# Mixture-of-experts gates spread to all partitions by DMA through DRAM instead of by a TensorE product

## The diff under test

Each chunk's gates are copied once to gateT (8 x 256, float32), stored by GpSimd's queue to a DRAM tensor gate_rows, and each expert's row is read back from there to all 128 partitions (128 KB written to SBUF for each of 16 rows) into one buffer, gate_row, once VectorE has multiplied with the row before. These transfers go in the queue of the weight loads, at the units named by GATE_ROW_UNIT; the first row of a chunk also waits for the store to land. VectorE reads gate_row in SBUF where it read PSUM. The product, its waits, the clearing of gateT and the low part of the gates are gone. Apart from that, the unused elementwise output of ScalarE's row sums, copy_out, becomes uint8 instead of bfloat16.

```diff
--- before.py
+++ after.py
@@ -7,6 +7,7 @@
 F32R = mybir.dt.float32r
 BF16 = mybir.dt.bfloat16
 I32 = mybir.dt.int32
+U8 = mybir.dt.uint8
 ALU = mybir.AluOpType
 ACT = mybir.ActivationFunctionType
 AX = mybir.AxisListType
@@ -153,10 +154,19 @@
 
 
         ADD_SLOT = {unit_of(c, "c", q, 1) + 2 + ((c, q) == (NCH - 1, E - 2)): (c, q) for c in range(NCH) for q in range(E) if (c, q) != (NCH - 1, E - 1)}
-        GATE_SLOT = {unit_of(c, "c", q, (c, q) != (NCH - 1, E - 1)): (c, q) for c in range(NCH) for q in range(E)}
+
 
         def gate_at(c):
             return unit_of(c, "g", 0, 0)
+
+        ADDED_AT = {e: at for at, e in ADD_SLOT.items()}
+
+        def gate_row_unit(c, q):
+
+            at = ADDED_AT[(c, q - 1)] if q else gate_at(c) + 2 * H + 5
+            return at + 1 + RAW + AHEAD
+
+        GATE_ROW_UNIT = {gate_row_unit(c, q): (c, q) for c in range(NCH) for q in range(E)}
 
         GATE_LOGITS, GATE_COPY, GATE_PICK, GATE_NORM, GATE_TURN = (
             {gate_at(c) + n: c for c in range(NCH)} for n in (2 * H, 2 * H + 1, 2 * H + 2, 2 * H + 3, 2 * H + 4))
@@ -184,7 +194,7 @@
         x_in = xring[:, :, :, :, 0:DM]
         aw_bc = sb("aw_bc", [P, DM])
         prod_out = sb("prod_out", [P, 2, DM], BF16)
-        copy_out = sb("copy_out", [P, 2, DM], BF16)
+        copy_out = sb("copy_out", [P, 2, DM], U8)
         score = sb("score", [P, 2, ROUND_TILES])
         rowsum = sb("rowsum", [P, 2, ROUND_TILES])
         penalty = sb("penalty", [P, ROUND_TILES])
@@ -224,7 +234,9 @@
         gsum = sb("gsum", [P, CB])
         grec = sb("grec", [P, CB])
         gate = sb("gate", [P, CB, E])
-        gateT = sb("gateT", [P, CHUNK], F32R)
+        gateT = sb("gateT", [E, CHUNK])
+        gate_row = sb("gate_row", [P, CHUNK])
+        gate_rows = nc.dram_tensor("gate_rows", [NCH, E, CHUNK], F32, kind="Internal").ap()
         osel = sb("osel", [P, 2, H, 2])
         ol = sb("ol", [P, CB, 2])
         omax = sb("omax", [P, CB])
@@ -257,7 +269,6 @@
         logit_ps = turn_ps[:, CHUNK:2 * CHUNK]
 
         out_ps = [feat_ps[:, b, 0:2 * H] for b in range(CB)]
-        gate_bc = turn_ps[:, 0:CHUNK]
 
         aw_loaded = sem("aw_loaded")
         ones_row_set = sem("ones_row_set")
@@ -316,9 +327,9 @@
         gexp_ready = sem("gexp_ready")
         gate_ready = sem("gate_ready")
         gate_turned = sem("gate_turned")
-        gateT_hi_ready = sem("gateT_hi_ready")
         gateT_ready = sem("gateT_ready")
-        gate_bc_ready = sem("gate_bc_ready")
+        gate_row_loaded = sem("gate_row_loaded")
+        gates_stored = sem("gates_stored")
         gated_ready = sem("gated_ready")
         rep_zeroed = sem("rep_zeroed")
         rep_added = sem("rep_added")
@@ -410,8 +421,21 @@
             pool.dma_start(out_bias_row[:, 0:H * E], gb2.rearrange("(o h) e -> o (h e)", o=1)).then_inc(prm_loaded, 16)
             pool.dma_start(out_bias_row[:, H * E:H * (E + 2)], hb.rearrange("(o h) c -> o (h c)", o=1)).then_inc(prm_loaded, 16)
 
+            def load_gate_row(c, q):
+                n = E * c + q
+                if q == 0:
+                    pool.wait_ge(gateT_ready, c + 1)
+                    pool.dma_start(gate_rows[c, :, :], gateT[:, :]).then_inc(gates_stored, 16)
+                    pool.wait_ge(gates_stored, 16 * (c + 1))
+                if n:
+
+                    pool.wait_ge(gated_ready, n)
+                pool.dma_start(gate_row[:, :], gate_rows[c, q, :].partition_broadcast(P)).then_inc(gate_row_loaded, 16)
+
             for u in range(SLOTS):
                 c, kind, q, half = UNITS[u]
+                if u in GATE_ROW_UNIT:
+                    load_gate_row(*GATE_ROW_UNIT[u])
                 if u in (0, 2):
 
                     r = FIRST_ROUNDS - 1
@@ -436,6 +460,9 @@
                     else:
                         wait_unit_used(pool, unit_of(c, "c", q - 1, half))
                     pool.dma_start(w2raw[:, half, :, :], src).then_inc(w2_loaded[half], 16)
+            for u in sorted(GATE_ROW_UNIT):
+                if u >= SLOTS:
+                    load_gate_row(*GATE_ROW_UNIT[u])
 
         @block.scalar
         def _(act):
@@ -672,7 +699,6 @@
             nc.vector.memset(xring[:, :, :, :, DM:DM + 1], 1.0).then_inc(ones_set, 1)
             nc.vector.memset(pwin[:, :, :], 0.0)
             nc.vector.memset(prob[:, :, :], 0.0)
-            nc.vector.memset(gateT[:, :].bitcast(F32), 0.0)
             nc.vector.memset(rep[:, :, :], 0.0).then_inc(rep_zeroed, 1)
 
             dve.wait_ge(ident_ready, 1)
@@ -788,14 +814,14 @@
 
             def add_expert(c, q):
                 n = E * c + q
-                dve.wait_ge(gate_bc_ready, n + 1)
+                dve.wait_ge(gate_row_loaded, 16 * (n + 1))
                 if q == 0:
                     dve.wait_ge(rep_zeroed, c + 1)
                 else:
                     dve.wait_ge(rep_added, n)
                 dve.wait_ge(z_read, read_count(panel_of(c, "c", q), MT - 1))
                 nc.vector.tensor_tensor(h2[:, :, :], h2[:, :, :],
-                                        gate_bc.unsqueeze(1).to_broadcast([P, HT, CHUNK]),
+                                        gate_row[:, :].unsqueeze(1).to_broadcast([P, HT, CHUNK]),
                                         ALU.mult).then_inc(gated_ready, 1)
                 dve.wait_ge(gated_ready, n + 1)
                 nc.vector.tensor_tensor(rep[:, :, :], rep[:, :, :], h2[:, :, :], ALU.add).then_inc(rep_added, 1)
@@ -803,10 +829,10 @@
             def add_last():
 
                 c, q = NCH - 1, E - 1
-                dve.wait_ge(gate_bc_ready, E * NCH)
+                dve.wait_ge(gate_row_loaded, 16 * E * NCH)
                 for m in range(HT):
                     dve.wait_ge(z_read, read_count(panel_of(c, "c", q), m))
-                    nc.vector.tensor_tensor(h2[:, m, :], h2[:, m, :], gate_bc, ALU.mult).then_inc(last_gated, 1)
+                    nc.vector.tensor_tensor(h2[:, m, :], h2[:, m, :], gate_row[:, :], ALU.mult).then_inc(last_gated, 1)
                     if m == HT - 1:
 
                         break
@@ -864,12 +890,8 @@
                 dve.wait_ge(gate_turned, c + 1)
                 if c:
 
-                    dve.wait_ge(gate_bc_ready, E * c)
-
-                nc.vector.tensor_copy(gateT[0:E, :], turn_ps[0:E, 0:CHUNK]).then_inc(gateT_hi_ready, 1)
-                dve.wait_ge(gateT_hi_ready, c + 1)
-                nc.vector.tensor_tensor(gateT[LOW:LOW + E, :], turn_ps[0:E, 0:CHUNK], gateT[0:E, :].bitcast(F32),
-                                        ALU.subtract).then_inc(gateT_ready, 1)
+                    dve.wait_ge(gate_row_loaded, 16 * E * c)
+                nc.vector.tensor_copy(gateT[:, :], turn_ps[0:E, 0:CHUNK]).then_inc(gateT_ready, 1)
 
             def copy_head_params():
                 dve.wait_ge(prm_turned, 1)
@@ -1109,20 +1131,11 @@
                                                    ident[:, :])
                     last.then_inc(feat_turned, 1)
 
-            def gate_broadcast(c, q):
-                n = E * c + q
-                pe.wait_ge(gateT_ready, c + 1)
-                if n:
-
-                    pe.wait_ge(gated_ready, n)
-
-                nc.tensor.matmul(gate_bc, sel[:, q:q + 1].to_broadcast([P, P]), gateT[:, :], start=True, stop=True).then_inc(gate_bc_ready, 1)
-
             def gate_logits(c):
                 pe.wait_ge(z_read, read_count(panel_of(c, "g", H - 1), MT - 1))
                 if c:
 
-                    pe.wait_ge(gated_ready, E * c)
+                    pe.wait_ge(gateT_ready, c)
                 for m in range(HT):
                     for head in range(H):
                         last = nc.tensor.matmul(logit_ps[32 * head:32 * head + E, :], gW2_sb[:, HT * head + m, :],
@@ -1239,8 +1252,6 @@
                     turn_gate(GATE_TURN[s])
                 if s == HEAD_SLOT:
                     head_logits(0)
-                if s in GATE_SLOT:
-                    gate_broadcast(*GATE_SLOT[s])
                 if third == 0 and FIRST_ROUNDS <= r - 2 < ROUNDS:
                     add_features(r - 2)
                 if third == 0 and r <= ROUNDS:
```

## The computation

```python
B, L, DM, H, E, HD = (512, 64, 768, 4, 8, 384)
mask = x.sum(-1) != 0
scores = jnp.where(mask, jnp.einsum('bld,d->bl', x, aw), -jnp.inf)
p = softmax(scores, axis=-1)
feature = jnp.einsum('bl,bld->bd', p, x)
g_h = relu(jnp.einsum('bd,hdk->bhk', feature, gW1) + gb1)
g_all = softmax(jnp.einsum('bhk,hke->bhe', g_h, gW2) + gb2, axis=-1)
gate = g_all[jnp.arange(b), D]                       # 512 x 8
h1 = relu((jnp.einsum('bd,edk->ebk', feature, eW1) + eb1[:, None]) * inv1[:, None] + bn1_b[:, None])
h2 = relu((jnp.einsum('ebk,eko->ebo', h1, eW2) + eb2[:, None]) * inv2[:, None] + bn2_b[:, None])
rep = jnp.einsum('be,ebo->bo', gate, h2)
out = (jnp.einsum('bo,hoc->bhc', rep, hW) + hb)[jnp.arange(b), D]
return softmax(out, axis=-1)
```

## Where the time went without the edit

| | |
|---|---|
| median of 3 runs | 578.17 us (577.89 to 578.84) |
| profiled execution | 579.37 us, span 577.6 us |
| PE busy | 520.2 us (90%) |
| PE weight load busy | 409.2 us (71%) |
| DVE busy | 480.0 us (83%) |
| ACT busy | 459.3 us (80%) |
| POOL busy | 88.3 us (15%) |
| DMA | 167.61 MB, mean 290 GB/s |

### One profiled run, no edit

How to read it: one execution, slowest core, us unless ns; L and a number is a source line. 1 busy time by engine, 2 the same in 40 slices (tenths; PEclk the granted TensorE clock), 3 DMA queues, 4 the chain that set the end, 5 groups by cost and what they waited for, 6 DMA issues and landing times.

```text
span 577.6 us, 10820 instructions
## 1 busy us (share of the span) xinstructions
PE 520.2 (90%) x3992; PEld 409.2 (71%) x3992; DVE 480.0 (83%) x919; ACT 459.3 (80%) x959; POOL 88.3 (15%) x130
## 2 busy tenths in 40 slices
PE   2567765888999999999999999999999999999996
PEld 0111121334987887878888888889889989998995
DVE  7899999997998897979999999665487786678664
ACT  6899999996998888888999899655566666666662
POOL 4000000001113020211121211112212222222210
PEclk9876678778999999999999999999999999999999
DMA  8999999999999999999999974545546656565620
GB/s 334 380 399 402 401 402 402 399 396 392 406 388 397 389 388 388 389 394 386 337 325 372 384 264 119 174 143 165 165 137 193 204 165 203 166 207 164 192 95 0
DMA packets 51910, 167.61 MB, mean 290 GB/s; under 512 B 4629, under 2 KB 4741, under 8 KB 51858
## 3 DMA queue, kind: packets, MB, share of 16 engines
q1 hardware_dynamic: 35344, 100.68, 45.5%
q0 software_dynamic: 16512, 66.25, 34.8%
q10 hardware_dynamic: 2, 0.00, 0.0%
HBM read 166.91 MB, written 0.00 MB: 289 GB/s over the span
## 4 chain that ended last, share of the span: by engine, by line
PE 55%; DVE 13%; issue 5%; ACT 1%; ACTq 0%; DVEq 0%
PE banks L977 10%; PE banks L979 9%; PE banks L978 9%; PE banks L987 9%; DVE prod_out L698 6%; PE banks L986 5%; PE banks L1081 4%; DVE wlo L686 4%; PE banks L1033 3%; PE banks L984 2%; PE banks L985 1%; DVE h_hi L784 1%; DVE h L797 1%; ACT copy_out L466 1%; PE banks L1154 1%
## 5 line engine op out<-in xcount | busy, mean ns | idle before, releaser
L698 DVE CUSTOM_DVE_ANT_0 prod_out<-xring,aw_bc 128x768 bf16<-128x768 f32 x256 | 233.4, 949 | 5.1 <-DMA xring<-in_r_x_dram 2.0
L466 ACT ACTIVATE copy_out<-xring 128x768 bf16<-128x768 f32 x256 | 212.7, 832 | 6.9 <-DMA xring<-in_r_x_dram 5.7
L686 DVE TENSOR_TENSOR wlo<-wraw,whi 128x1152 fp32r<-128x1152 f32 x106 | 142.7, 1352 | 33.1 <-ACT whi L451 32.9
L451 ACT ACTIVATE whi<-wraw 128x1152 fp32r<-128x1152 f32 x106 | 122.8, 1159 | 49.7 <-PE banks L979 28.3
L977 PE MATMUL banks<-feat,whi 128*128 128x256 f32 x441 | 126.9, 288 | 1.3 <-ACT h L516 0.8
L979 PE MATMUL banks<-feat,wlo 128*128 128x256 f32 x441 | 124.7, 283 | 0.0
L978 PE MATMUL banks<-feat,whi 128*128 128x256 f32 x441 | 124.7, 283 | 0.0
L1081 PE MATMUL banks<-xring,pwin 128*32 128x384 f32 x992 | 111.2, 588 | 8.5 <-ACT pwin L484 8.4
L431 POOL DMA_DIRECT2D wraw<-in_L_rec_eW_dram x90 | 68.3, 759 | 246.0 <-DVE wlo L686 240.2
L977 PEld LDWEIGHTS banks<-feat,whi 128*128 128x128 f32 x441 | 84.5, 192 | 2.0 <-ACT h L516 1.0
L978 PEld LDWEIGHTS banks<-feat,whi 128*128 128x128 f32 x441 | 84.5, 192 | 0.0
(11 more groups left out here) (138 smaller groups left out, 577.9 us busy)
## 6 DMA issues: line engine op xcount, KB each, us to landing
xring<-in_r_x_dram SPq DMA_DIRECT2D x128, 768.0 KB, 8.4
wraw<-in_L_rec_eW_dram POOLq DMA_DIRECT2D x90, 576.0 KB, 5.2
wraw<-in_L_rec_gW_dram POOLq DMA_DIRECT2D x16, 576.0 KB, 6.2
w2raw<-in_L_rec_eW_dram POOLq DMA_DIRECT2D x6, 576.0 KB, 8.3
w2raw<-in_L_rec_gW_dram POOLq DMA_DIRECT2D x1, 48.0 KB, 5.6
h<-in_L_rec_eb_dram POOLq DMA_DIRECT2D x1, 24.0 KB, 4.9
h<-in_L_rec_bn_g_dram POOLq DMA_DIRECT2D x1, 24.0 KB, 4.8
h<-in_L_rec_bn_b_dram POOLq DMA_DIRECT2D x1, 24.0 KB, 5.1
```

Source lines behind the costliest of these rows:

```text
L451: nc.scalar.activation(whi[:, split_slot(u), :, :], wraw[:, raw_slot(u), :, :], ACT.Copy).then_inc(hi_ready, 1)
L466: nc.scalar.activation(copy_out[:, t % 2, :], x_in[:, r % RING_ROUNDS, j, i, :], ACT.Copy, accum_out=rowsum[:, r % 2, t:t + 1]).then_inc(s ...
L686: nc.vector.tensor_tensor(wlo[:, split_slot(u), :, :], wraw[:, raw_slot(u), :, :], whi[:, split_slot(u), :, :].bitcast(F32), ALU.subtract) ...
L698: nc.vector.tensor_tensor_reduce(out=prod_out[:, t % 2, :], in0=x_in[:, r % RING_ROUNDS, j, i, :], in1=aw_bc[:, :], scale=1.0, scalar=0.0, ...
```

## A guess before measuring

TensorE was taken to set the pace from 190 us, with VectorE nearly as full and DMA saturated until about 340; -1.5 + 0.9 + 0.3 = -0.3 us gave about 577.9 us, range 576.5 to 580.6.

## Timing with the edit

The kernel now needs 0.76% more time.

The changed kernel took 582.96 us (median of 4 runs, 581.99 to 585.47) against 578.37 us (4 runs, 577.89 to 578.84): a ratio of 1.0076, 95% interval 1.0056 to 1.0097. It is slower by 4.6 us and lies above the range of the prediction. Its profiled execution took 581.99 us, span 580.2 us; it is the shortest of the four.

The account below looks back on a forecast made before the run.

Parts of the forecast that it names:

- the term for the first row: First row, wanted at 212.0 us: store then load at 4 us each land about 213; 0.3 us lost.
- VectorE's stall: At the first row VectorE stalls some 1 us, mostly hidden because TensorE has its next weights; 0.3 us remains.
- the strongest way to be slower: First row's transfers 7 us each, softmax turns delayed 2 us, last row landing after 4.9 us: about 580.9 us; slower 0.31.
- The tail: Last expert's row, issued at 566.6, lands after 3.3 us at 569.9, 0.9 us late, all on the final chain.
- The products taken away: 16 spreading products leave TensorE, each costing 0.12 us; 1.2 us gained after 340 us, 0.3 before: 1.5 us.
- half weight for the early ones: Of the six products before 340 us, where VectorE is also full, half is counted: 0.3 us gained.
- VectorE's multiplication: Keeps its cost when reading SBUF: 947 ns reading PSUM, 958 for the addition beside it from SBUF alone.
- Weight loads held in the queue: Weight loads held behind the waits for store and rows still have about four units of slack.
- The byte output: The byte output should leave ScalarE's row sum at its 832 ns.

## Looking back

### Why the prediction was wrong

It forecast no change, 577.9 us, from three terms: 1.5 us gained by 16 spreading products less, 0.9 us lost at the tail, and 0.3 us lost at the first row. The kernel took 582.96 us, 0.76% more.

**The main cause: the first gate row comes 6 us too late, and TensorE stalls behind VectorE.** VectorE needs the row of the first expert at 212 us and gets it at 218. It waits 6.8 us; ScalarE's softmax exponential waits 7.0 us for VectorE's maximum, and TensorE, whose program has the turn of the probabilities next, waits 2.1 us for them and then 1.3 us for h. With this one row spread by a TensorE product and everything else as changed, the kernel took 579.27 us, 0.9995 of the kernel before; between two kernels that both spread the last row by a product, the one that loads the first row took 582.96 us and the one that spreads it too took 578.64: 4.3 us for the first row. In the trace of the former TensorE falls 4.2 us behind: it is idle for 3.1 us, and then its clock is at the lower level for a while (0.50, that is 1.2 GHz, in 224 to 226 us), so that six products take 2.52 us instead of 1.46. The changed kernel's own trace is of its shortest execution (581.99 us); there the waits were 3.4 us, the clock stayed at 1.00, and the work behind began 3.1 us late.

**The step that failed is the term for the first row**, put at 0.3 us and measured at 4.3. It failed in two places.

- Its two transfers, a store of the gates and a load of the row, were taken at 4 us each, without a row of that stage that shows such a time. They landed after 7.7 and 5.4 us. The store was issued 0.76 us behind a 576 KB weight load in the same queue, which the prediction named but gave no time. That load landed at 212.2 us and the store at 212.4; in the trace of the kernel before the same load had taken 7.6 us, so that the wait behind it could have been read there. With store and row issued ahead of that load the store landed after 4.9 us and the row came after 5.8, and the kernel fell to 578.87 us, with all rows still through DRAM. In the stage with room on the DMA engines (a mean share of 0.56 at 400 to 450 us) the second chunk's store landed after 3.9 us, again 0.2 us behind the weight load ahead of it (issued at 439.18, 4.4 us). The Trainium skill, "DMA: Bandwidth & Descriptors", section "Queues, rings and completion order", says, where it describes the queues of SyncE and ScalarE, that on each DMA engine descriptors are consumed in ring order, though a later one may finish its write before an earlier one. The run with the swapped order agrees with the first part for GpSimd's queue, by 7.7 against 4.9 us.
- VectorE's stall was said to be mostly hidden because TensorE already had its next weights. Weights were not what it ran out of: it ran out of probabilities and of h, both of which pass through VectorE or through ScalarE waiting for VectorE. In these traces the hidden part is a stretch of time, not a share: a stall of 3.4 us left TensorE waiting 0.2 us, one of 6.8 us 3.4 us, and one of 7.5 us cost it 3.1 us of waiting and 1.1 us of slower clock. Some 3.2 to 3.4 us were hidden each time. That such a wait can also cost clock stood nowhere in the prediction.

The prediction did name this as the strongest way to be slower (7 us for each transfer, 2 us of delay through the softmax turns, a last row 2.5 us late, 580.9 us). That mechanism is the one that came; its delay measured about 4 us and not 2, and it was not the path that the forecast followed. Its sum has a slip as well: 578.17 - 1.5 + 2 + 2.5 gives 581.2, and both figures lie above the 580.6 us at which the stated range ends.

**The tail** was right in kind: the last row can't be asked for before the seventh expert's multiplication, and it lands 3.2 us after its issue (3.3 had been estimated). In the timeline the last multiplications start 1.2 us later and the output is finished 0.8 us later; in the medians of two kernels that differ in this row alone it is worth 0.6 us (579.27 against 578.64). 0.9 us was forecast.

**The products taken away** were forecast to give 1.5 us. With 14 of the 16 gone and both exposed rows spread by products the kernel took 0.9984 of the one before (0.9975 to 0.9994): 0.9 us, with 0.3 to 1.4 us in the interval. At the recorded 0.28 us each, 14 products would have given 3.9 us, which the interval excludes; the step of 0.12 us to the next start gives 1.7 us if every product counts in full, and about 1.4 us with the forecast's half weight for the early ones, which is the upper end of the interval. The two products of that kernel are not the old ones but plain float32 ones over 8 partitions, so that the gain is not measured cleanly. VectorE's multiplication kept its cost, as forecast: 952 ns from SBUF against 947 from PSUM.

**Weight loads held in the queue** cost nothing, as forecast: with the queue still held for 7.5 us behind the store, but VectorE not waiting, the loss was gone. **The byte output** cost nothing: alone it made 0.9999 of the time before, with ScalarE at 833 ns.

**What stays open:** the changed kernel scatters more (581.99 to 585.47 us) than the kernel before (577.89 to 578.84, and 578.38 to 580.84 in 30 runs on another chip). So does the one with only the last row as a product (581.44 to 586.77), while the one with only the first row as a product does not (578.30 to 579.50), nor the one with store and row ahead of the weight load (577.98 to 580.39). The scatter thus comes with the late first row. The traces of the first two show two parts of it: the row took 5.4 us in the execution of 581.99 us and 6.1 us in the one of 582.96, and only in the latter did the clock fall. That a later row or a longer stretch at the lower clock makes the longest executions is likely but not shown, since none of them was traced.

### What to carry to other kernels

A trip through DRAM costs two landings in a row, and each must be priced at its place in its own queue: see what is issued directly ahead of it and when that lands, and how full the DMA engines are at that moment. Here a store of 8 KB landed 0.2 to 0.3 us behind the 576 KB load ahead of it, and no sooner. Then compare the landing with the moment the data is wanted; the first use and the last use are the ones without slack, and here one row of 16 made the loss. Where an engine in the middle of a chain stalls, ask for every product that passes through it, not only for the stock of weights: a stall of 3.4 us was nearly free here, and one of 6.8 us cost over three. Then read TensorE's clock behind the wait: in one trace it was at half after 2.8 us of idling, which added 1.1 us.

### What the runs showed of the hardware

- An 8 KB store took 7.7 to 7.8 us from issue to landing behind a 576 KB load in the same GpSimd queue with the DMA engines saturated (three traces), 4.9 us when that load came after it, and 3.9 us behind a load at a DMA share of 0.56. Behind a load it landed 0.2 to 0.3 us after it each time. GpSimd issued the transfer that waited for it another 0.3 us later.
- TensorE's granted clock was at its lower level (0.50, 1.2 GHz) in 224 to 226 us after a wait of 2.8 us, and six 128 x 256 float32 products took 2.52 us where they took 1.46 at 1.00. After a wait of 2.1 us, six products and one of 1.3 us it stayed at 1.00.
- A 128 KB load of one row to all partitions took 5.4 to 6.1 us for the first row in the saturated stage (three traces), 10.0 us directly behind two weight loads there, and 3.2 us at the end, with no weight load beside it. The Trainium skill's "DMA: Bandwidth & Descriptors", section "Anatomy of one DMA — SWDGE (gpsimd) path", fits a DMA by 2.0 us plus its bytes over 436 GB/s, which for 128 KB gives an estimate of 2.3 us; the trace's 3.2 us from issue to landing is above that, and the measured value is the one to count with.
- A GpSimd DMA issue took 0.54 us for the store and 0.57 us for a row, against 0.76 us for a weight load.
